# A graph layer with layernorm: eight index groups for GpSimd instead of ten, ranks instead of node numbers in the merge table, and another order of work in every slot of ScalarE and VectorE

## The diff under test

Five edits, made together.

1. `POOL_LANES` goes from 4 to 6: VectorE builds the lane masks of groups 0 to 5, GpSimd those of the eight groups 6 to 13. Flag groups 11 to 13 move to steps 11 to 13.
2. The copies into `bias_rows` and `ones_r` move ahead of the wait for the relation types; the split of the loop weights into `w_high` and `w_low` moves from ahead of the first pair to behind the gather list (around the residuals of pairs 18 and 19), and TensorE waits for it in slot 18.
3. The merge table holds ranks, in fp16: the count of changes of destination up to the edge within its window. VectorE computes them with a scan (three more instructions), TensorE turns them once more, VectorE copies them to `row_rank`. Table and loads have half the bytes.
4. ScalarE runs `copy_xt(s+2)` ahead of the three roots of the slot.
5. VectorE runs `low(s+2)` ahead of the three reciprocals of the slot.

```diff
-POOL_LANES = 4
+POOL_LANES = 6
@@ startup
-                for group in range(GROUPS):
-                    if k == group + max(0, group - 10):
-                        step_f(group)
+                if 0 <= k < GROUPS:
+                    step_f(k)
@@ tables
-    key_table = nc.dram_tensor("key_table", (FTP, P), F32).ap()
+    rank_table = nc.dram_tensor("rank_table", (FTP, P), F16).ap()
-        keys = sb("keys", [P, 2, UNIT, P], F32)
+        ranks = sb("ranks", [P, 2, UNIT, P], F16)
@@ VectorE, before the relation types arrive
+            nc.vector.tensor_copy(bias_rows[:, :], zero[:, :])
+            nc.vector.tensor_copy(ones_r[:, :], ones[:, :])
@@ VectorE, weights
-            nc.vector.tensor_copy(bias_rows[:, :], zero[:, :])
-            nc.vector.tensor_copy(ones_r[:, :], ones[:, :])
...
-            nc.vector.tensor_copy(bias_high[:, :], bias_b[:, :])
-            link(nc.vector.tensor_copy(w_high[:, :], w_main[:, :]))
+            link(nc.vector.tensor_copy(bias_high[:, :], bias_b[:, :]))
...
-            nc.vector.tensor_tensor(w_low[:, :], w_main[:, :], w_high[:, :].bitcast(F32), ALU.subtract).then_inc(w_ready, 1)
@@ prepare_lists, k == 0
-                    link(nc.vector.tensor_copy(key_row[0:FTP, :], key_f[0:FTP, :]))
-                    nc.vector.tensor_copy(key_row[0:FTP, 0:1], key_f[0:FTP, RUN:P]).then_inc(key_rows_ready, 1)
+                    link(nc.vector.tensor_scalar(key_step[0:FTP, :], key_eq[0:FTP, :], -1.0, 1.0, ALU.mult, ALU.add))
+                    link(nc.vector.tensor_tensor_scan(key_rank[0:FTP, :], key_step[0:FTP, :], key_step[0:FTP, :], 0.0, ALU.add, ALU.max))
+                    link(nc.vector.tensor_tensor(key_rank[0:FTP, :], key_rank[0:FTP, :], key_step[0:FTP, :], ALU.subtract))
+                    link(nc.vector.tensor_copy(rank_row[0:FTP, :], key_rank[0:FTP, :]))
+                    nc.vector.tensor_copy(rank_row[0:FTP, 0:1], key_rank[0:FTP, RUN:P]).then_inc(rank_rows_ready, 1)
@@ prepare_lists, k == 3
+                    nc.vector.tensor_copy(row_rank[:, :], misc_ps[:, 0:FTP])
@@ VectorE, behind the gather list
+            nc.vector.tensor_copy(w_high[:, :], w_main[:, :]).then_inc(w_split, 1)
             low(HOLD)
             low(HOLD + 1)
+            dve.wait_ge(w_split, 1)
+            nc.vector.tensor_tensor(w_low[:, :], w_main[:, :], w_high[:, :].bitcast(F32), ALU.subtract).then_inc(w_split, 1)
@@ VectorE, each slot
+                low(s + 2)
                 if s - 2 in block_end and s - 2 >= HOLD:
                     reciprocals(block_end[s - 2])
                 if s - 2 in late_at:
                     reciprocals_held(late_at[s - 2])
                 if s - 3 in group_end:
                     fix_reciprocals(group_end[s - 3])
-                low(s + 2)
@@ ScalarE, each slot
+                copy_xt(s + 2)
                 if s - 2 in block_end and s - 2 >= HOLD:
                     deviation(block_end[s - 2])
                 if s - 2 in late_at:
                     deviation_held(late_at[s - 2])
                 if s - 2 in group_end:
                     fix_deviation(group_end[s - 2])
-                copy_xt(s + 2)
@@ TensorE
+                if s == HOLD:
+                    pe.wait_ge(w_split, 2)
...
+                    pe.wait_ge(rank_rows_ready, 1)
+                    nc.tensor.transpose(misc_ps[:, 0:FTP], key_rank[0:FTP, :], ident[0:FTP, 0:FTP])
```

More of the change, by code:

```diff
@@ L174, in gnn_layernorm_kernel @@
         row_key = sb("row_key", [P, FTP], F32)
+        row_rank = sb("row_rank", [P, FTP], F32)
         w_offset = sb("w_offset", [1, MTP], I32)
@@ L202, in gnn_layernorm_kernel @@
         FIELDS = 3
-        lane_of = keys[:, :, :, :].rearrange("p a b d -> p (a b d)")[:, 0:GROUP * P].bitcast(F16).rearrange("p (c l) -> p c l", l=P)
+        lane_of = ranks[:, :, :, :].rearrange("p a b d -> p (a b d)")[:, 0:2 * GROUP * P].rearrange("p (c l) -> p c l", l=P)
         sort_space = gathered[:, :, :].rearrange("p a d -> p (a d)").bitcast(F16)
@@ L242, in gnn_layernorm_kernel @@
         key_f, next_f, key_eq, key_at = (onehot[:, i * P:(i + 1) * P] for i in range(2, 6))
-        key_row = placed[:, 0:P]
+        key_rank, key_step = placed[:, 0:P], placed[:, P:2 * P]
+        rank_row = placed[:, 2 * P:2 * P + P // 2].bitcast(F16)
         w_mean = scratch(2 * KT)
@@ L279, in gnn_layernorm_kernel @@
         w_ready = sem("w_ready")
+        w_split = sem("w_split")
         scale_made = sem("scale_made")
@@ L308, in gnn_layernorm_kernel @@
         message_loaded = [sem(f"message_loaded{i}") for i in range(WINDOW_RING)]
-        keys_loaded = [sem(f"keys_loaded{i}") for i in range(2)]
-        key_rows_ready = sem("key_rows_ready")
-        key_table_out = sem("key_table_out")
+        ranks_loaded = [sem(f"ranks_loaded{i}") for i in range(2)]
+        rank_rows_ready = sem("rank_rows_ready")
+        rank_table_out = sem("rank_table_out")
         same_built = sem("same_built")
@@ L329, in gnn_layernorm_kernel @@
         repair_open = sem("repair_open")
-        own_keys_loaded = sem("own_keys_loaded")
+        own_ranks_loaded = sem("own_ranks_loaded")
         own_keys_used = sem("own_keys_used")
@@ L475, in _, with load_ranks @@
             after = bass.AP(tensor=padded_dst.tensor, offset=1, ap=[[RUN, FTP], [1, P]])
-            def load_keys(u):
+            def load_ranks(u):
                 size = min(UNIT, FTP - u * UNIT)
-                sp.dma_start(keys[:, u % 2, 0:size, :].rearrange("p t k -> p (t k)"),
-                             key_table[u * UNIT:u * UNIT + size, :].rearrange("t k -> (t k)").partition_broadcast(P)).then_inc(keys_loaded[u % 2], 16)
+                sp.dma_start(ranks[:, u % 2, 0:size, :].rearrange("p t k -> p (t k)"),
+                             rank_table[u * UNIT:u * UNIT + size, :].rearrange("t k -> (t k)").partition_broadcast(P)).then_inc(ranks_loaded[u % 2], 16)
             def load_window(i):
@@ L498, in _ @@
                 if s == LISTS_AT + 4:
-                    sp.wait_ge(key_rows_ready, 1)
-                    sp.dma_start(key_table, key_row[0:FTP, :]).then_inc(key_table_out, 16)
+                    sp.wait_ge(rank_rows_ready, 1)
+                    sp.dma_start(rank_table, rank_row[0:FTP, :]).then_inc(rank_table_out, 16)
                 if s == LISTS_AT + 10:
-                    sp.wait_ge(key_table_out, 16)
+                    sp.wait_ge(rank_table_out, 16)
                     for u in range(2):
-                        load_keys(u)
+                        load_ranks(u)
                 if s - 7 in late_at:
@@ L519, in _ @@
                         sp.wait_ge(same_built, f + 1)
-                        load_keys(f // UNIT + 2)
+                        load_ranks(f // UNIT + 2)
             for i in range(2):
@@ L832, in reciprocals_held, with same_ranks @@
                 nc.vector.reciprocal(rstd[:, ln_slot(b), :], std[:, ln_slot(b), :]).then_inc(held_scale, 1)
-            def same_keys(i):
+            def same_ranks(i):
                 if i % UNIT == 0:
-                    dve.wait_ge(keys_loaded[(i // UNIT) % 2], 16 * (i // UNIT // 2 + 1))
+                    dve.wait_ge(ranks_loaded[(i // UNIT) % 2], 16 * (i // UNIT // 2 + 1))
                 wait(dve, f_product, i - WINDOW_RING + 1)
-                nc.vector.tensor_scalar(same[:, i % WINDOW_RING, :], keys[:, (i // UNIT) % 2, i % UNIT, :], row_key[:, i:i + 1], None, ALU.is_equal).then_inc(same_built, 1)
+                nc.vector.tensor_scalar(same[:, i % WINDOW_RING, :], ranks[:, (i // UNIT) % 2, i % UNIT, :], row_rank[:, i:i + 1], None, ALU.is_equal).then_inc(same_built, 1)
             def add_rows(i):
@@ L936, in _ @@
                     for i in range(3):
-                        same_keys(i)
+                        same_ranks(i)
                 for f in fs:
                     if f + 3 < FT:
-                        same_keys(f + 3)
+                        same_ranks(f + 3)
                 if s in late_at:
@@ L967, in _ @@
                     key = row_key[:, bass.ds(i, 1)]
-                    dve.wait_ge(own_keys_loaded, 16 * i + 16)
+                    dve.wait_ge(own_ranks_loaded, 16 * i + 16)
                     dve.wait_ge(repair_done, i + 1)
@@ L1233, in first_pair @@
                 if q == 0:
-                    pe.wait_ge(w_ready, 2)
+                    pe.wait_ge(w_ready, 1)
                 turn(q + 2)
```

2 lines of the change are left out of this document (1 added, 1 removed).

## The computation

```
hx   = einsum('ni,rio->rno', x, weight)          # 8 relations
msg  = hx[edge_type, src]
agg  = segment_sum(msg, dst, 50000)
node = agg * sqrt(.5) + h_bias + (x @ loop_weight) * sqrt(.5)
out  = layernorm(x + node)                       # no learned scale
```

## The kernel as it stood

| | |
|---|---|
| median of 3 runs | 727.04 us (724.49 to 727.18) |
| the profiled execution: its time | 727.0 us |
| its span from first to last instruction | 725.0 us |
| mean granted TensorE clock | 0.955 |
| TensorE matmul busy | 637.4 us (88%) |
| VectorE busy | 555.3 us (77%) |
| GpSimd busy | 514.3 us (71%) |
| ScalarE busy | 476.1 us (66%) |

### Profiler output for the unedited kernel

One profiled execution on the slowest core, in us unless ns is written; L12 is line 12 of the kernel. 1 busy time (PEld: TensorE's weight loads), 2 busy tenths in 40 slices (PEclk: granted clock), 3 DMA queues, 4 the chain that ended last, 5 costly groups with the idle time before them and its releaser, 6 DMA issues. The chain is left out here.

```text
span 725.0 us, 15648 instructions
## 1 busy us (share of the span) xinstructions
PE 637.4 (88%) x4510; PEld 567.9 (78%) x4510; DVE 555.3 (77%) x1825; ACT 476.1 (66%) x1140; POOL 514.3 (71%) x496
## 2 busy tenths in 40 slices
PE   1998786998999899999999999999999999999440
PEld 1776566998999899999999998888787888888310
DVE  5999568676777676666666799889898999999650
ACT  3599256567676667656565667777777777777640
POOL 4999996777777777777776604667676667677573
PEclk9999799999999999999999999999999999999755
DMA  5633125798898897877777799889999999997621
GB/s 177 216 116 117 51 81 172 238 341 307 313 313 291 306 312 280 274 261 242 234 250 244 222 296 301 296 278 335 320 319 301 323 336 331 328 333 267 216 97 43
DMA packets 69953, 182.68 MB, mean 252 GB/s; under 512 B 12730, under 2 KB 28512, under 8 KB 69871
## 3 DMA queue, kind: packets, MB, share of 16 engines
q1 hardware_dynamic: 49727, 133.52, 54.7%
q0 software_dynamic: 19584, 47.23, 20.2%
q10 hardware_dynamic: 560, 0.92, 0.4%
HBM read 104.98 MB, written 82.97 MB: 259 GB/s over the span
## 5 line engine op out<-in xcount | busy, mean ns | idle before, releaser
L789 DVE TENSOR_TENSOR xt_low<-xt_ps,xt_high 128x512 fp32r<-128x512 f32 x231 | 158.3, 686 | 90.6 <-ACT xt_high L1013 89.5
L1189 PE MATMUL y_ps<-w_high,xt_high 128*128 128x256 f32 x712 | 201.7, 283 | 0.0
L1189 PE MATMUL y_ps<-w_high,xt_low 128*128 128x256 f32 x712 | 201.4, 283 | 0.0
L1189 PE MATMUL y_ps<-w_low,xt_high 128*128 128x256 f32 x712 | 201.3, 283 | 0.0
L595 POOL DMA_INDIRECT out_rows<-y_fix,fix_at x99 | 99.2, 1002 | 82.1 <-ACT y_fix L1085 61.4
L1013 ACT ACTIVATE xt_high<-xt_ps 128x512 fp32r<-128x512 f32 x231 | 136.1, 590 | 27.8 <-PE xt_ps L1157 27.4
L1051 ACT ACTIVATE y_out<-y_ps,rstd 128x256 f32<-128x256 f32 x356 | 147.5, 469 | 0.2 <-DVE rstd L827 0.2
L1157 PE MATMUL xt_ps<-ident,x_in 128*128 128x128 f32 (+1 forms) x784 | 121.3, 279 | 23.6 <-DMA x_in<-in_x 7.5
L1189 PEld LDWEIGHTS y_ps<-w_high,xt_low 128*128 128x128 f32 x712 | 135.9, 191 | 7.8
L1189 PEld LDWEIGHTS y_ps<-w_low,xt_high 128*128 128x128 f32 x712 | 136.4, 192 | 0.6
L566 POOL DMA_INDIRECT gathered<-in_x,src_at x105 | 110.1, 1049 | 37.2 <-issue 27.1
(11 more groups left out here) (166 smaller groups left out, 1060.1 us busy)
## 6 DMA issues: line engine op xcount, KB each, us to landing
out_rows<-y_out SPq DMA_DIRECT2D x97, 512.0 KB
x_in<-in_x SPq DMA_DIRECT2D x96, 512.0 KB, 5.3
message_in<-message_rows SPq DMA_DIRECT2D x99, 128.0 KB, 5.0
keys<-key_table SPq DMA_DIRECT2D x12, 512.0 KB, 7.2
column_of<-out_rows SPq DMA_DIRECT2D x9, 512.0 KB, 7.0
out_rows<-column_of SPq DMA_DIRECT2D x9, 512.0 KB, 4.3
w_rel<-in_L_gnn_weight SPq DMA_DIRECT2D x1, 2048.0 KB, 11.0
gathered<-in_x,src_at POOLq DMA_INDIRECT x105
```

Of the source, the lines that this page charges most:

```text
L789: nc.vector.tensor_tensor(xt_low[:, q % XT_RING, :], xt_ps[q % 2][:, :], xt_high[:, q % XT_RING, :].bitcast(F32), ALU.subtract).then_inc(l ...
L1189: return nc.tensor.matmul(to, xt[:, at_row:at_row + P], w, start=start, stop=stop)
```

## Timing with the edit

New time over old: 0.990, so faster.

The changed kernel takes 718.25 us (median of 4 runs, 717.95 to 719.23) against 726.59 us (4 runs, 724.49 to 727.18): ratio 0.990, 95% interval 0.9883 to 0.9916. That is faster by 1.0%, and by more than the 0.5% that the prediction set as its bound. The forecast was 719.1. The profiled execution took 718.14 us for a span of 716.4; of 727.0 us, 8.9 are gone.

The account below looks back on a forecast made before the run. Bounds taken: GpSimd in the first stage, TensorE in the mixed slots, VectorE and ScalarE in the fixes. Terms -2.1 + 0.1 - 4.0 - 1.9 = -7.9 us took 727.0 to 719.1 us, range 711.5 to 727.

Parts of the forecast that it names:

- First stage: Sorting stage: the long stall moves from flag group 9 to 12; VectorE's low weight parts end 2.1 us earlier.
- the lock on lane blocks: Rival, first stage: VectorE's two new lane blocks shut GpSimd out, group 12 is 2.1 us later; 721.2 us, chance 0.07.
- Ranks: Merge table: VectorE's three more instructions are covered, one more turn on TensorE costs 0.1 us, smaller loads count 0.
- more gain: Rival: register-read waits go, the fixes' second half costs nothing, or loads free DMA; 714 or 709 us, chance 0.15.
- Mixed slots: TensorE's waits for copies and residuals fall from 4.1 to under 1 us, the register reads' 5.3 stay: -4.0 us.
- a fall of the 5.3: Sign of being wrong, mixed slots: TensorE's 5.3 us of waits at register reads follow the other waits down.
- Fixes, first half: With ScalarE's copy first, one VectorE gap goes: 0.38 us in each of 11 periods of four slots, -4.2 us.
- Fixes, second half: The norm waits behind residual and reciprocal, 0.5 us less a gap of 0.29, over 10 periods: +2.3 us.
- If nothing were lost in the second, -7: Bound for both halves of the fixes together: -7 us if the second half loses nothing.
- The stage's gain is all: Rival: TensorE's waits in the mixed slots stay and the fixes come out even; 725 us, chance 0.18.
- Slower: the norm behind the residual: Rival, fixes: ScalarE lacks slack in every block, each of some 44 costs 0.5 us more; about 735 us, chance 0.15.
- The lower bound given, 711.7: Whole kernel: the low end said to follow from the bounds of 9.4 in the mixed slots and -7 in the fixes.

Follow-up runs that it names:

- e7_lanes7: The changed kernel with POOL_LANES = 7, so seven lane groups for GpSimd: 709.02 us, ratio 0.9765.
- e4_ranks: The kernel before with only the merge table of ranks in fp16 added: 725.1 us, ratio 0.9988.
- e10_before_again: The kernel before, unchanged, profiled a second time: 726.74 us.
- e1_stage: The kernel before with only the changes of lanes, flag group steps and weight split: 722.42 us, ratio 0.9961.
- e2_act: The kernel before with only ScalarE's copy put ahead of the roots: 717.59 us, ratio 0.989.
- e5_recip_first: The changed kernel with VectorE's reciprocals ahead of the residuals again: 715.45 us, ratio 0.9859.
- e8_both: The changed kernel with POOL_LANES = 8 and VectorE's reciprocals ahead of the residuals again: 705.72 us, ratio 0.972.
- e9: The changed kernel with POOL_LANES = 7 and VectorE's reciprocals ahead of the residuals again: 705.99 us, ratio 0.9743.
- e6_lanes8: The changed kernel with POOL_LANES = 8, so six lane groups for GpSimd: 710.07 us, ratio 0.9783.
- e11: The changed kernel with POOL_LANES = 7 and the weight split ahead of the first pair again: 710.12 us, ratio 0.979.
- e3_dve: The kernel before with only VectorE's residual put ahead of the reciprocals: 757.99 us, ratio 1.044.

## Review

### Why the prediction was right

**First stage: right, to a few tenths.** Group 12 was put at 91.9 and came at 92.04; the stall at 8 us, it was 7.71; the next sort groups at 98.3, 102.8 and 106.1, they came at 98.19, 102.72 and 106.07; GpSimd's last lane at 96.0, it was 95.93. So 0.59 us per lane, 3.45 us lost per sort group and 0.2 us per lane block place this stall. With seven lane groups (e7_lanes7) the same sum had group 13 at 92.4, and GpSimd finished it at 89.73, 2.7 us sooner. The sum adds 3.45 us for each group built and VectorE builds one in 4.37 us, so while VectorE goes on building, each 0.1 us of error in the other terms grows to 0.5 us. In the changed kernel it can't grow: VectorE has built 13 groups and waits 8.41 us for TensorE before the last:

```profile
88.46 2.47 DVE L762 TENSOR_TENSOR gathered<-gathered,work 128x2226 f16<-128x2226 f16 x1
99.34 0.93 DVE L757 TENSOR_TENSOR gathered<-work 128x742 f16<-128x742 f16 x1 [8.41 <-PE y_ps L1237]
```

The rival "the lock on lane blocks" falls: it needed group 12 at 94.0. The rule of the Trainium skill (SBUF — State Buffer, Who interferes with whom), that a tensor_scalar in a two-port mode blocks GpSimd for its whole length, does not describe the lane blocks here; whether they run in such a mode no trace shows. The term was -2.1 to turn 24 and measured -1.8. Two small parts were off: with the weight split out of its way VectorE's first sort group started at 29.19 for 30.37, 1.2 us earlier for an estimate of 1.7, and w_low, left out, held TensorE for 0.47 us.

**Ranks: right, as far as it can be told.** The +0.1 stands beside -0.7 us in e4_ranks, whose interval only just leaves out no change. That run's profiled execution is the fastest of its eleven, so its stages are no guide to where 0.7 us would come from. `same_ranks` takes 0.28 us at the median, as `same_keys` did. The -10 us of the rival "more gain" fall with the unchanged periods.

**Mixed slots: right in size, wrong in the step.** The step said that TensorE's waits for copies and residuals fall from 4.1 to under 1 us and the register reads' 5.3 stay. They are 5.3 (3.8 + 1.5) and 2.2: the named wait rose and the other fell, together 9.4 to 7.5. So I named a mechanism that did not act as said, and a fall of the 5.3 was one of the signs by which I said I would be wrong. The register reads don't follow the order either: they are 5.3, 5.5, 4.3 and 1.9 us in before, e10_before_again, e4_ranks and e1_stage, all in the old order. One read takes 0.31 us at the median of 111 in both profiled executions, the longest 1.59 us before and 1.29 after; what makes some of them long is open. What was said of the norm holds: from the end of `masked` to the norm it is 0.71 us before and 0.72 after, at the median of 46 blocks. How much of the -4.0 belongs to the orders can be read only loosely, since the same order gives different lengths. Turns 24 to 150, us:

| order in the slots | kernels | mean |
|---|---|---|
| as before | 271.75, 272.02 (e10), 268.65 (e1), 269.80 (e4) | 270.6 |
| copy first | 268.66 (e2), 267.33 (e5), 266.80 (e8), 269.81 (e9) | 268.2 |
| copy and residual first | 267.77 (after), 267.29 (e6), 268.24 (e7), 266.41 (e11) | 267.4 |
| residual first | 289.17 (e3) | |

Within a row they spread by up to 3.4 us; between the first and the third the means differ by 3.1. Two kernels with the old order, e1_stage and e4_ranks, are 3.1 and 2.0 us shorter than before in this stretch, each in the fastest execution of its set, so a difference of this size needs no new order. The medians give less: e2_act is 8.0 us faster (7.0 to 9.1), and 7.3 of these lie behind turn 164, which leaves 0.7 us (-0.3 to 1.8) for the copy's place in the mixed slots. The term of -4.0 is thus not shown to be the order's; 0 to 3 us of it can be, and the rest is open. One wait that was not foreseen is new in the changed kernel: ScalarE's copy of messages stands 5.9 us, in four waits, for scatters to land.

**Fixes, first half: right.** The period was to fall by 0.38 us and fell from 11.80 to 11.42; e2_act shows that the copy's place does it, and e3_dve that the residual's doesn't. The term was 11 times that, -4.2, and came to -3.35 between turns 164 and 208: the first two periods are of another length and gave nothing (10.15 and 11.13 us before, 10.11 and 11.37 after; the second is 10.72 in e2_act). And +0.6 us is added at the start of the fixes (150 to 164), which e2_act and e5_recip_first don't have. Both are the price of edit 5.

**Fixes, second half: right in the period, mis-sized in the count.** The period was to rise by 0.2 us and rose from 11.50 to 11.71, through the cause named: the norm behind the residual. But of the ten periods from 208 to 248 only eight are of that kind, +1.7; the first two, in which the slots' pattern changes over, took 10.74 and 10.79 us for 11.70 and 11.19 (by turns), -1.4. So the stretch grew by 0.3. The term was written as 0.2 x 10 = 2.3; as it stands that is 2.0, and 0.23 a period would give 2.3. "If nothing were lost in the second, -7" was the bound, and e2_act has it: -4.0 - 3.05 = -7.0.

**The sum** was -7.9 and is -8.9 in the profiled executions, -8.3 between the medians. The fixes gained 0.85 us less than said in the first half and lost 0.6 at their start; the second half lost 2.0 less than said, and 0.7 us came after turn 248. These misses nearly cancel, and the -4.0 of the mixed slots was met by waits other than the one named. So part of the hit is luck. The lower bound given, 711.7, doesn't follow from the terms either: with -9.4 and -7 they give 727.0 - 2.1 + 0.1 - 9.4 - 7 = 708.6.

**The rivals.** "The stage's gain is all" falls with e2_act: the orders are worth more than the stage (717.59 against 722.42). "Slower: the norm behind the residual" fell for this change, but its mechanism is real: in e3_dve it costs 32 us. I had put its deciding point at ScalarE's idle time behind the carry. The runs put it elsewhere: as long as the copy is ahead of the root, the residual does not depend on the root, and the chain masked, root, copy, residual, reciprocal, norm is cut. With the cut, edit 5 costs 2.8 us (718.25 against 715.45) and 4.4 (e6_lanes8 against e8_both); without it 32. "More gain" fell too: the second half of the fixes still costs 0.3 us and halved loads left its periods as they were. The waits of the register reads did fall, by 3.1 us, but as in the old order of e1_stage.

**What the change left.** Its stage kept the stall of 7.7 us, and one number more, `POOL_LANES = 7`, takes all but 0.33 us of it away: 9.2 us by the medians of two sets.

### What to carry to other kernels

Engines with queues in order couple through the order within a slot: put first what hangs on nothing new, and an instruction that waits for another engine last, and check each chain that goes to and fro between two engines before a step is moved on both of them. One of two edits that look alike gave 8 us and the other took 3 (32 by itself), so time them apart. Where a slow helper engine feeds a stage, a count such as "so many instructions at 0.59 us and so much lost beside each neighbour" placed a stall to 0.2 us where the neighbour had run out of work, and missed by 2.7 us where it had not; it says which split to try, and a run has to say which is best.

### What the runs showed of the hardware

A stall of TensorE costs more than its length. With 7 lane groups the stall shrinks from 7.71 to 0.33 us, by 7.4, and sort group 13 comes 9.3 us earlier. The rest is slow matmuls: in the changed kernel the matmuls of flag group 12 take 2.46 us, and 6.15 us pass from their start to the next sort group (92.04 to 98.19). Without a stall the matmuls take 1.34 us and the same stretch 3.57 (84.86 to 88.43 in e7_lanes7). That is 2.6 us for the clock; 7.4 + 2.6 is 10.0, and 0.7 us of it is lost again, since with seven lane groups TensorE reaches flag group 12 later, at 84.86 for 84.17 (an estimate, 83.21 + 0.96). The price isn't fixed: the stretch behind a stall of 7.72 us is 5.16 us in e1_stage (92.45 to 97.61), and behind one of 7.41 us it is 6.35 in before and 5.84 in e10_before_again (77.28 to 83.12). The granted clock by stretch (the last three numbers of a row are clock, DMA share and GB/s), first the changed kernel, then e7_lanes7:

```profile
84.00:100.00 16.00, 8.29 (x36) 5.55 (x34) 7.59 (x6) 4.96 (x10) 11.93 (x11) 0.68 0.21 64
```

```profile
84.00:100.00 16.00, 13.59 (x82) 10.12 (x80) 14.11 (x18) 7.78 (x15) 5.73 (x3) 1.00 0.45 136
```

0.68 is a mean of full clock (2.4 GHz) and of a part at half (1.2 GHz): TensorE stood from 84 to 92 us and then worked slowly. Without the stall the clock is full there.

The same program's first stage differs from run to run: the two profiled executions of the kernel before read their sorted lists at 109.60 and 109.21.
